# Weighing the experts' returned rows with diagonal matrices on TensorE

## The diff under test

ScalarE makes 32 diagonal matrices in the loop over the tiles: the identity, each row scaled by a token's share. Behind the loop, TensorE multiplies each returned block with its diagonal and sums both experts' products in PSUM, four blocks per bank; VectorE adds a whole bank to `x`. The weighing on VectorE and ScalarE and the `keep_busy` products of this stage are gone, and the projections `ask` stand in another order among the turns. The diagonals lie in one new buffer and in three quarters of `l1_values`.

```diff
+        sides = [st.sb("sides", [128, 8, 128])] + [core.l1_values[:].rearrange("p b q i k -> p (b q i k)")[:, 1024 * n:1024 * n + 1024].rearrange("p (u s) -> p u s", s=128) for n in (1, 2, 3)]
+        side = lambda k, t: sides[(T * k + t) // 8][:, (T * k + t) % 8, :]
         down = [st.ps(f"down{r}", [128, 512]) for r in range(2)]
+        sums = moved + down
...
             pe.wait_ge(raised_done, TILES)
+            pe.wait_ge(takenT_done, TILES)
             pe.wait_ge(given_done, TILES)
-            spare = down[1][:, 384:512]
-            pe.wait_ge(norm.var_done, 1)
-            keep_busy(nc, core, spare, 24)
+            pe.wait_ge(side_done, 2 * T)
+            for g in range(G):
+                pe.wait_ge(back_in[0][g], 16)
+                pe.wait_ge(back_in[1][g], 16)
+                for t in range(4 * g, 4 * g + 4):
+                    out = sums[g][:, 128 * (t % 4):128 * (t % 4) + 128]
+                    for k in range(2):
+                        last = nc.tensor.matmul(out, side(k, t), back[:, k, t, :], start=(k == 0), stop=(k == 1))
+                last.then_inc(summed, 1)
             norm.turn(pe, 0)
-            keep_busy(nc, core, spare, 10)
             norm.turn(pe, 1)
+            pe.wait_ge(x_done, 1)
+            queries.ask(pe, 0)
             pe.wait_ge(hiddenT_done, TILES)
-            keep_busy(nc, core, spare, 10)
             norm.turn(pe, 2)
-            pe.wait_ge(takenT_done, TILES)
-            queries.ask(pe, 0)
+            pe.wait_ge(x_done, 2)
             queries.ask(pe, 1)
-            keep_busy(nc, core, spare, 10)
             norm.turn(pe, 3)
+            pe.wait_ge(x_done, 4)
             queries.ask(pe, 2)
             queries.ask(pe, 3)
...
+            def prepare_side(n):
+                if n == 0:
+                    act.wait_ge(shares_done, 1)
+                k, t = divmod(n, T)
+                nc.scalar.activation(side(k, t), core.ident[:], ACT.Copy, scale=share[:, 3 - k, t:t + 1]).then_inc(side_done, 1)
+
             for i in range(TILES + 2):
                 if there(i - 2):
                     take_hidden(i - 2)
                 if there(i):
                     bend(i)
+                if 0 <= i - 5 < 2 * T:
+                    prepare_side(i - 5)
             bring_back(act, 0)
...
             norm.begin()
-            act.wait_ge(shares_done, 1)
-
-            def weigh(g):
-                act.wait_ge(back_in[0][g], 16)
-                for t in range(4 * g, 4 * g + 4):
-                    last = nc.scalar.activation(back[:, 0, t, :], back[:, 0, t, :], ACT.Copy, scale=share[:, 3, t:t + 1])
-                last.then_inc(weighed, 1)
-
-            weigh(0)
-            weigh(1)
             norm.deviate(act, 0)
-            weigh(2)
             norm.deviate(act, 1)
-            weigh(3)
...
             for g in range(G):
-                dve.wait_ge(back_in[1][g], 16)
-                for t in range(4 * g, 4 * g + 4):
-                    last = nc.vector.scalar_tensor_tensor(x[:, t, :], back[:, 1, t, :], share[:, 2, t:t + 1], x[:, t, :], ALU.mult, ALU.add)
-                last.then_inc(added, 1)
-                dve.wait_ge(added, g + 1)
-                dve.wait_ge(weighed, g + 1)
-                nc.vector.tensor_tensor(x[:, 4 * g:4 * g + 4, :], x[:, 4 * g:4 * g + 4, :], back[:, 0, 4 * g:4 * g + 4, :],
+                dve.wait_ge(summed, g + 1)
+                nc.vector.tensor_tensor(x[:, 4 * g:4 * g + 4, :], x[:, 4 * g:4 * g + 4, :], sums[g][:].rearrange("p (t d) -> p t d", d=D),
                                         ALU.add).then_inc(x_done, 1)
```

More of the change, by code:

```diff
@@ L1299, in moe @@
         back_in = [[st.sem(f"back_in{k}{g}") for g in range(G)] for k in range(2)]
-        added, weighed, shares_done = st.sem("added"), st.sem("weighed"), st.sem("shares_done")
+        side_done, summed, shares_done = st.sem("side_done"), st.sem("summed"), st.sem("shares_done")
         x_done, first_keys = st.sem("x_done"), st.sem("first_keys")
```

## The computation

```python
gates = (einsum('bsd,de->bse', x, Wg) + bg) / (TEMP + 1e-06)
weights, indices = top_k(gates, 2)
weights = softmax(weights, axis=-1)
h = silu(einsum('bsd,edf->bsef', x, W1) + b1)
all_out = einsum('bsef,efd->bsed', h, W2) + b2
gathered = take_along_axis(all_out, indices[..., None], axis=2)
out = sum(gathered * weights[..., None], axis=2)
...
x = x + L1_ffn(layernorm(x), ...)
x = x + L2_xattn(layernorm(x), ctx, ctx, mask, ...)   # begins with layernorm(x) @ Wq
```

## The kernel as it stood

| What | Before |
|---|---|
| Median of 3 runs | 1069.25 us (1068.12 to 1069.73) |
| Profiled execution, its own time | 1070.25 us |
| Span of its profile | 1068.5 us |
| TensorE busy | 860.7 us (81%) |
| VectorE busy | 791.5 us (74%) |
| ScalarE busy | 570.3 us (53%) |
| GpSimd busy | 445.7 us (42%) |
| Mean granted TensorE clock | 0.923 |

### Its profile

One profiled execution on the slowest core, in us unless ns is written; L12 is line 12 of the kernel. 1 busy time (PEld: TensorE's weight loads), 2 busy tenths in 40 slices (PEclk: granted clock), 3 DMA queues, 4 the chain that ended last, 5 costly groups with the idle time before them and its releaser, 6 DMA issues. The chain is left out here.

```text
span 1068.5 us, 26400 instructions
## 1 busy us (share of the span) xinstructions
PE 860.7 (81%) x10387; PEld 623.1 (58%) x10387; DVE 791.5 (74%) x1840; ACT 570.3 (53%) x1300; POOL 445.7 (42%) x286
## 2 busy tenths in 40 slices
PE   4173498789839995789879898989898988878888
PEld 3062354678626764445556676767676766644567
DVE  4989787678665544788787859586877768788964
ACT  4172144467614444467687464655647483346764
POOL 4101020597226775298206333342516262618710
PEclk9597699899859998699979999999999999999989
DMA  5411000400061114000100000000000100000001
GB/s 155 114 53 79 1 1 0 164 3 2 6 226 45 53 51 101 12 1 2 28 23 2 26 4 26 2 26 3 26 20 9 27 2 2 3 1 2 2 2 40
DMA packets 27127, 35.95 MB, mean 34 GB/s; under 512 B 7835, under 2 KB 20444, under 8 KB 26238
## 3 DMA queue, kind: packets, MB, share of 16 engines
q1 hardware_dynamic: 21310, 27.84, 8.2%
q0 software_dynamic: 2496, 5.12, 1.7%
q10 hardware_dynamic: 3200, 1.31, 0.5%
HBM read 26.98 MB, written 7.27 MB: 32 GB/s over the span
## 5 line engine op out<-in xcount | busy, mean ns | idle before, releaser
L1829 PE MATMUL soft_expert_ps<-soft_W,soft_slots 128*32 128x128 f32 x4096 | 136.9, 276 | 15.7 <-issue 8.6
L2100 DVE TENSOR_TENSOR soft_outs<-soft_expert_ps,soft_bias 128x512 f32<-128x512 f32 x128 | 87.0, 686 | 73.4 <-PE soft_expert_ps L1829 73.4
L1829 PEld LDWEIGHTS soft_expert_ps<-soft_W,soft_slots 128*32 128x32 f32 x4096 | 105.2, 110 | 47.7 <-issue 43.2
L1921 ACT ACTIVATE soft_slots<-soft_slot_ps 128x512 f32<-128x512 f32 x128 | 69.3, 593 | 78.2 <-PE soft_slot_ps L1815 76.4
L945 POOL TENSOR_TENSOR l_prob<-l_prob,l_inv 128x1024 f32<-128x1024 f32 x48 | 91.3, 1901 | 42.2 <-DVE l_inv L1099 41.6
L2002 POOL TENSOR_TENSOR l_ring<-l_ring,soft_inv 128x1024 f32<-128x1024 f32 x15 | 39.1, 2632 | 106.2 <-DVE soft_inv L2093 57.7
L1084 DVE TENSOR_REDUCE l_under<-l_score 128x16 f32<-128x1024 f32 x48 | 58.7, 1222 | 29.0 <-PE l_score L1162 14.8
L2002 POOL TENSOR_TENSOR soft_spread<-soft_spread,soft_inv 128x1024 f32<-128x1024 f32 x16 | 41.3, 2610 | 73.9 <-DVE soft_inv L2093 73.9
L974 PE MATMUL l_turned<-ident,l_prob 128*128 128x128 f32 x384 | 53.3, 283 | 22.5 <-POOL l_prob L945 22.5
L1843 PE MATMUL soft_mix_ps<-soft_outs,soft_combT 128*64 128x128 f32 x1024 | 70.1, 279 | 1.5 <-DVE soft_acc L2116 1.5
L1048 ACT ACTIVATE l_probT<-l_turned 128x512 f32<-128x512 f32 x96 | 52.2, 594 | 34.8 <-PE l_turned L974 34.8
(11 more groups left out here) (435 smaller groups left out, 2196.4 us busy)
## 6 DMA issues: line engine op xcount, KB each, us to landing
moe_w<-in_moe_W SPq DMA_DIRECT2D x2, 2048.0 KB, 10.2
soft_W<-in_soft_W SPq DMA_DIRECT2D x16, 256.0 KB, 2.7
kept<-early SPq DMA_DIRECT2D x1, 2048.0 KB, 6.3
l_keys<-in_moe_b SPq DMA_DIRECT2D x1, 2048.0 KB, 8.6
l_asked<-kept SPq DMA_DIRECT2D x1, 2048.0 KB, 13.2
ctxT<-in_ctxT SPq DMA_DIRECT2D x1, 1024.0 KB, 5.2
moe_rows<-xn_tok SPq DMA_DIRECT2D x4, 256.0 KB, 3.7
expert_rings<-moe_back SPq DMA_DIRECT2D x4, 256.0 KB, 5.8
```

Source lines behind the costliest of these rows:

```text
L1829: last = nc.tensor.matmul(expert_ps[c][32 * j:32 * j + 32, h, tt, :], slots[u % 3][:, h, tt, 128 * c + 32 * j:128 * c + 32 * j + 32], W[i ...
L1921: last = nc.scalar.activation(slots[u % 3][:, h], slot_ps[h][:], ACT.Copy)
L2100: nc.vector.tensor_tensor(outs[u % 3][:, c].rearrange("p h t d -> p (h t) d"), expert_ps[c][:].rearrange("p h t d -> p (h t) d"), bias[i % ...
```

## A guess before measuring

Behind the loop VectorE was taken to set the pace, with TensorE late at the end. Last addition 1.0 us earlier plus 1.5 us at the end gave 2.5 us saved, so 1066.7 us, range 1064.2 to 1069.6.

## On the chip

Run time stayed within half a per cent, down by 0.32%.

| What | Before | Changed |
|---|---|---|
| Median of 20 runs each | 1068.94 us (1065.78 to 1070.85) | 1065.70 us (1060.43 to 1071.08) |
| Ratio, 95% interval | | 0.9968 (0.9954 to 0.9983) |
| Profiled execution, its own time | 1070.25 us | 1068.2 us |
| Span of its profile | 1068.5 us | 1066.4 us |
| VectorE busy | 791.5 us | 786.7 us |

The changed kernel is faster by 0.32%, 3.4 us of 1069, with an interval of 1.8 to 4.9 us. The forecast was 2.55 us (from 1069.25 to 1066.7).

What follows compares the result with a forecast made beforehand.

Steps and rivals of the forecast that it cites:

- The loop takes the diagonals for nothing: Loop over 39 tiles: 32 scalings of some 0.32 us fit ScalarE's 46.3 us idle time, so the loop should not grow.
- VectorE sets the pace: Behind the loop: 3.6 us per group, 1.14 us of it weighing; removing that saves about 3.4 us over the last three groups.
- the first addition comes 1 us later: Behind the loop: TensorE starts near 423.8, so VectorE's first addition comes near 427.9 instead of 426.84.
- A group's products cost about 4.1 us at the low clock: Behind the loop, on TensorE: eight products, 2.05 us in the loop, cost about 4.1 us at granted clock 0.50.
- the clock rises during the second or third group: Behind the loop: dense products raise TensorE's clock, so the last addition begins near 436.6, 1 us earlier than before.
- The end is worth 1.5 us: End of the stage behind the loop: one projection placed earlier and the filler dropped save another 1.5 us.
- Slower, if the clock stays low through all four groups: Behind the loop: 16.4 us of products at 0.50, last addition 2.6 us later, about 1071.5 us in all; slower had chance 0.12.
- order and filler are the whole gain: Stage behind the loop: rival explanation crediting TensorE's new order and the missing filler with the gain; no chance given.
- the clock is the whole gain: Stage behind the loop: rival explanation; full clock without moved weighing would bring the stage to about 25 us; no chance given.

## Looking back

### Why the prediction was right, and where a term was off

The main cause: VectorE no longer weighs the rows, and behind VectorE's last addition TensorE works at the full clock and in a shorter order. The stage behind the loop over the experts' tiles became 3.54 us shorter (28.37 to 24.83 us, from the issue of the returned rows' transfers to the next layer's first score), and the 20 runs of each kernel show 3.4 us (1.8 to 4.9). Of the 3.54 us, 1.25 come from VectorE, whose last addition begins that much sooner, and 2.29 us from what follows it: about 1.2 us from TensorE's new order without filler (`keep_busy`, products of no use) and 1.1 us from the granted clock, which the products bring from 0.50 to 0.99.

1. *The loop takes the diagonals for nothing.* Right. One of the 32 scalings takes 0.39 us from start to end. The forecast 0.32 us fits the spacing of such scalings in a row: in the kernel before four of them, 0.385 us each, took 1.26 us. The loop from the first to the last tile took 92.1 us (92.2 before), and ScalarE's idle time ahead of its copies fell from 50.8 to 41.5 us. The Trainium skill, "ScalarE: Activation LUTs", section "What ACT_TABLE_LOAD costs", gives 186 ns plus 0.833 ns per element plus about 93 ns per pointer operand; by that an ACTIVATE over 128 elements with a pointer scale is an estimated 386 ns, and the trace's 391 ns agrees.

2. *VectorE sets the pace, and without weighing it saves some 3.4 us over three groups, but the first addition comes 1 us later.* Right in the mechanism. In four kernels with the weighing on VectorE (the kernel before, the same with the new order, with 170 and with 216 more fillers) the last addition began 17.78 to 17.79 us behind the issue, whatever TensorE's order was and whatever the clock was in the first 10 us. With the products it began at 16.53 us; the forecast, 436.6 us in the old trace, is 16.74 us behind its issue. The first addition came 1.32 us later (8.30 against 6.98 us), and from first to last addition it was 8.23 us instead of 10.80, 2.57 us less; the difference of the two is the 1.25 us. The missing 0.8 us of the 3.4 is VectorE's second addition, which waited 0.83 us for TensorE. The forecast does not name such a wait, though its own parts need one: 427.9 + 10.8 - 3.4 is 435.3, not 436.6.

3. *A group's products cost about 4.1 us at the low clock, and the clock rises during the second or third group.* Right in direction and place: the first group's products ran from 422.21 to the addition at 426.00, 3.79 us where 4.1 was forecast, and the granted clock was 0.50 from 424 to 428 us and 0.99 from 428 to 432, near the end of the second group. TensorE started 4.51 us behind the issue where the forecast had 3.9; it waits for both queues' rows, while VectorE had waited for one queue's (3.88 us). The later start and the shorter products partly cancel, which is luck: the first addition came at 8.30 us, and the forecast was 8.0. The cost of the low start was then measured by itself: with 132 fillers between the loop and the sums the clock stayed at 1.00, the first addition began at 6.42 us and the last at 13.70, 2.83 us earlier than in the changed kernel, and nothing behind it changed (8.30 us both). In that run the rows also landed 0.18 us sooner. So behind the issue the products take 4.08 us off the last addition at the full clock, and the low clock gives 2.83 of them back.

4. *The end is worth 1.5 us.* The term that was mis-sized: it was 2.29 us. The forecast counted the projection that moved ahead and the filler that went, and put the clock at nothing here, though it expected the clock to rise before. With the weighing left on VectorE and only the order and filler changed, the part behind the last addition fell from 10.59 to 9.39 us at a clock of 0.50 for most of it: 1.20 us. With the products, and the old order and filler put back behind them, it was 9.26 us: 1.33 us for the clock. In the changed kernel, which has both, it is 8.30 us. So the two are of like size and nearly add. The rows show where the clock acts: the second projection, which the last turn waits behind, took 2.04 us with the new order at 0.50 and 1.10 us in the changed kernel at 1.00.

5. *Slower, if the clock stays low through all four groups.* It did not; in no profile of a kernel with the products did it stay low for more than about two groups. The Trainium skill, "TensorE: Matmul & The Clock Gate", section "What's actually happening", says that "the default state is throttled, and activity releases the throttle". The traces agree: the same stage stood at 0.50 to about 443 us with fillers of ten between waits, and at 0.99 from 428 us with gapless products.

That order and filler are the whole gain falls: with the old order and its filler put back behind the products the stage took 25.52 us, which keeps 2.85 of the 3.54 us. That the clock is the whole gain falls too, since the last addition came 1.25 us earlier and the clock did not move it in the kernel that weighs on VectorE. What a full clock would give that kernel behind its last addition stays open: with 170 and with 216 more fillers behind the loop the clock fell again before the projections, and it took 1070.79 and 1071.0 us, no gain.

The two profiles differ by 2.1 us, less than the stage, and that is no contradiction. The changed kernel already stood 2.0 us earlier at the first tile of the loop (322.4 against 324.4), ahead of all that the change touches; and from the first score to the end it took 623.9 us against 620.3, with some 41 us of that time at the clock of 0.50 against 34. How much of the other layers runs at the low clock differs between executions of one kernel: of the changed kernel's 20 runs the four fastest (1060.4 to 1061.3 us) show a mean clock of 0.934 to 0.936, the three slowest (1068.5 to 1071.1) 0.922 to 0.928. The kernels with 132 and with 100 fillers ahead of the products lie some 8 and 9.5 us under the kernel before (ratios 0.9926 in 4 runs and 0.9911 in 5), more than the 6.4 and 4.9 us of their stage; whether the change itself shifts the later stretches is open.

### What to carry to other kernels

Move elementwise weighing from a saturated engine to products with diagonals when the diagonals can be made in another engine's idle time and TensorE would otherwise stand still: here the weighing's 1.1 us per group went away, and the loop that makes the diagonals took no longer. Price the products at the clock that the stretch before them leaves: after an idle wait the first group cost 3.79 us instead of 2.05. Keeping TensorE busy without a gap while the transfers are under way took another 2.8 us off the stage, but it delayed the issue of these transfers by 0.8 us, so count from a point ahead of the fillers: 2.1 us are left. Then read the last part of the stage separately, since the order and filler there (a turn that waits behind a projection) were worth about as much, 1.2 us, as the weighing brought on balance.

### What the runs showed of the hardware

The clock did not stay the same over the same turns. In the changed kernel it came up to 0.99 during gapless products and then held at 1.00 through the turns and projections, where TensorE's longest idle time was 1.30 us. In the kernel before with 216 more fillers it stood at 1.00 as well when the turns began. But TensorE had been idle for 2.07 us ahead of the first of them, and the clock fell at 433.5 us, 0.4 us into that turn and ahead of the first of the fillers of ten. The other two falls look alike: with 170 more fillers at about 428.5 us, behind 2.94 us of idle time, and with 100 fillers ahead of the products at about 424.8 us, in the middle of gapless products that had begun 1.3 us earlier behind 1.95 us of idle time. So these runs did not test whether fillers of ten between the turns keep a clock that is up; they show that such fillers did not bring it up from 0.50 in the kernel before.

Fillers right behind the loop had a price elsewhere. From the start of the last scatter's descriptors to the issue of the transfers back it was 2.38 us in the changed kernel (415.32 to 417.70) and 2.39 us in the kernel before, but 2.8 to 3.2 us in the four kernels with fillers there. What causes the delay was not tried.
